# One operand of VectorE's long operations moved to PSUM in a graph network kernel

### What is the reference?

```python
# 1: weights with a softmax over incoming and one over outgoing edges
norm = sqrt(softmax_by(edge_weight, dst) * softmax_by(edge_weight, src))
x += segment_sum(norm[:, None] * h[src], dst)
# 2: two rounds of attention by cosine, with a softmax over each node's edges
for b in beta:
    nh = h / max(norm(h), eps)
    e = b * sum(nh[src] * nh[dst])
    h = relu(segment_sum(h[src] * softmax_by(e, dst)[:, None], dst))
x += h
# 3: one matrix per edge type (16), summed over edges
x += segment_sum(h[src] @ weight[edge_type_16], dst)
# 4: one matrix per edge type (32), the mean over edges, and a term of the node itself
x += segment_sum(h[src] @ w[edge_type_32], dst) / max(degree, 1) + h @ self_weight + bias
```

### What does the change do?

Operands that VectorE's long operations read from SBUF are put into PSUM: the node numbers for the one-hots (copied there ahead of each pass), the factors of EDGE's messages (copied there for each group), the exponentials of AGNN's messages (ScalarE writes them twice, to PSUM and to SBUF), the dot products and the group maxima. To make room, the spread scores of AGNN have one buffer of two banks in place of two. The sums by source node take bfloat16 one-hots and the exponentials as three bfloat16 parts, in pieces of 13 columns (before: 4) and 4 turns (before: 2). The diff, cut to its core:

```diff
         assert self.ends[0] > 1
-        self.piece = max(c for c in range(1, 7) if self.cols % c == 0)
+        self.piece = max(c for c in range(1, 14) if self.cols % c == 0)
         slots = self.lanes * self.cols
...
-        o = COLS + 2 * PC * P
-        low_hot = weights[0:LANES, COLS:o].rearrange("p (s c n) -> p s c n", s=2, c=PC)
-        high_exp = weights[0:LANES, o:o + 2 * PC * NB].rearrange("p (s c n) -> p s c n", s=2, c=PC)
+        o = TURNS * (PC * P // 2)
+        low_hot = pd[:, 0:o].bitcast(BF16).rearrange("p (s c n) -> p s c n", s=TURNS, c=PC)
+        even = PC * 3 * NB + PC * 3 * NB % 2
+        parted = pd[:, o:o + TURNS * even // 2].bitcast(BF16).rearrange("p (s m) -> p s m", s=TURNS)
+        o += TURNS * even // 2
+        assert o + 2 * PC * NB <= NI * FIELDS
+        exp_3 = Z[:, COLS:COLS + 3 * COLS // 2].bitcast(BF16).rearrange("p (k c) -> p k c", k=3)
         low_c, high_c = hot_c, bin_c
...
         prod = sb("prod", [P, 2, ITEMS, D])
-        dot = sb("dot", [P, 2, ITEMS])
-        gmax = sb("gmax", [P, 2, ITEMS])
         run = sb("run", [P, RING * ITEMS], BF16)
...
         pbig, prow, p_max, p_sum = ps[:, 0:4, :], ps[:, 4:6, :], ps[:, 6, :], ps[:, 7, :]
-        p_v = pbig.rearrange("p (s a) c -> p s a c", s=2)
+        p_v = pbig[:, 0:2, :]
+        numbers_2, numbers_7 = ps[:, 2, 0:P], ps[:, 7, 0:P]
+        dot = ps[:, 2, P:P + 2 * ITEMS].rearrange("p (s j) -> p s j", s=2)
+        gmax = ps[:, 2, P + 2 * ITEMS:P + 4 * ITEMS].rearrange("p (s j) -> p s j", s=2)
+        p_factor = ps[:, 7, P:P + 3 * ITEMS].rearrange("p (s j) -> p s j", s=3)
+        p_exp = ps[:, 3, 0:2 * ITEMS].rearrange("p (s j) -> p s j", s=2)
         HALF = ITEMS // 2
...
         p_items = p_sum
+        high_hot = pbig.rearrange("p (s a) c -> p s (a c)", s=2)[:, :, 0:PC * NB].rearrange("p s (c b) -> p s c b", c=PC)
+        iota_ps = ps[:, 6, 0:P]
         node_sums = ps[:, 0:pl.banks, :].rearrange("p a c -> p (a c)")
...
                 sp.wait_ge(scattered[s], pl.stages * 16 * CH)
+            sp.wait_ge(out_summed, 1)
             sp.dma_start(pd[:, 0:NI * FIELDS], bins_dst.rearrange("(p n) f -> p (n f)", p=P)).then_inc(bins_loaded_d, 16)
...
                     act.wait_ge(summed, done(e + at.g - 2))
-                    nc.scalar.activation(msg[:, at.two, :, D], shifted[:, at.two, :], ACT.Exp).then_inc(exp_made, 1)
+                    nc.scalar.activation(p_exp[:, at.two, :], shifted[:, at.two, :], ACT.Exp).then_inc(exp_made, 1)
+                    nc.scalar.activation(msg[:, at.two, :, D], shifted[:, at.two, :], ACT.Exp).then_inc(mass_made, 1)
...
             link(v.tensor_copy(low_c, tmp_i))
-
+            rest = tmp_i.bitcast(F32)
+            link(v.tensor_copy(exp_3[:, 0, :], out_exp))
+            link(v.tensor_tensor(rest, out_exp, exp_3[:, 0, :], ALU.subtract))
+            link(v.tensor_copy(exp_3[:, 1, :], rest))
+            link(v.tensor_tensor(exp_3[:, 2, :], rest, exp_3[:, 1, :], ALU.subtract))
+            dve.wait_ge(pads_stored, 16)
+            dve.wait_ge(iota_spread, 1)
...
                 dve.wait_ge(piece_used, at.g + 1)
-                v.tensor_tensor(high_exp[:, at.slot, :, :], iota[0:LANES, 0:NB].unsqueeze(1).to_broadcast([LANES, PC, NB]),
-                                high_c[:, cols].unsqueeze(2).to_broadcast([LANES, PC, NB]), ALU.is_equal).then_inc(high_made, 1)
-                v.tensor_tensor(low_hot[:, at.slot, :, :], iota[0:LANES, 0:P].unsqueeze(1).to_broadcast([LANES, PC, P]),
-                                low_c[:, cols].unsqueeze(2).to_broadcast([LANES, PC, P]), ALU.is_equal)
+                v.tensor_tensor(high_hot[:, at.two, :, :], iota_ps[:, 0:NB].unsqueeze(1).to_broadcast([P, PC, NB]),
+                                high_c[:, cols].unsqueeze(2).to_broadcast([P, PC, NB]), ALU.is_equal).then_inc(high_made, 1)
+                v.tensor_tensor(low_hot[:, at.slot, :, :], iota_ps[:, 0:P].unsqueeze(1).to_broadcast([P, PC, P]),
+                                low_c[:, cols].unsqueeze(2).to_broadcast([P, PC, P]), ALU.is_equal)
                 dve.wait_ge(high_made, at.g + 1)
-                v.tensor_tensor(high_exp[:, at.slot, :, :], high_exp[:, at.slot, :, :],
-                                out_exp[:, cols].unsqueeze(2).to_broadcast([LANES, PC, NB]), ALU.mult).then_inc(piece_made, 1)
-
-            run_pass(dve, [(0, piece)], count=COLS // PC, ring=2)
+                v.tensor_tensor(parted[:, at.slot, 0:PC * 3 * NB].rearrange("p (c k b) -> p c k b", c=PC, k=3),
+                                high_hot[:, at.two, :, :].unsqueeze(2).to_broadcast([P, PC, 3, NB]),
+                                exp_3[:, :, cols].rearrange("p k c -> p c k").unsqueeze(3).to_broadcast([P, PC, 3, NB]),
+                                ALU.mult).then_inc(piece_made, 1)
+
+            run_pass(dve, [(0, piece)], count=COLS // PC, ring=TURNS)
             dve.wait_ge(out_summed, 1)
             link(v.tensor_copy(out_sum[:, :], p_sum[:, 0:NB]))
+            for k in range(1, 3):
+                link(v.tensor_tensor(out_sum[:, :], p_sum[:, k * NB:(k + 1) * NB], out_sum[:, :], ALU.add))
             v.memset(x_sb[:, :, :], 0.0).then_inc(x_cleared, 1)
...
                 e, own = ps_.every, ps_.own
+                link(v.tensor_copy(numbers_2 if ps_.softmax else numbers_7, iota[:, 0:P]))
...
                     nodes = items(ps_.local, at).unsqueeze(2).to_broadcast([P, ITEMS, P])
-                    every = iota[:, 0:P].unsqueeze(1).to_broadcast([P, ITEMS, P])
+                    every = (numbers_2 if ps_.softmax else numbers_7).unsqueeze(1).to_broadcast([P, ITEMS, P])
                     if ps_.softmax:
...
                         v.tensor_tensor(hot_d[:, at.three, :, :], every, nodes, ALU.is_equal).then_inc(hot_f_direct, 1)
+                    if ps_.kind == EDGE:
+                        v.tensor_copy(p_factor[:, at.three, :], items(pdf[:, :, 3], at)).then_inc(factor_kept, 1)
...
                     v.reduce_max(gmax[:, at.two, :].rearrange("p (a j) -> p a j", a=2),
-                                 p_v[:, at.two, :, 0:HALF * P].rearrange("p a (j e) -> p a j e", j=HALF), AX).then_inc(group_max, 1)
+                                 p_v[:, :, 0:HALF * P].rearrange("p a (j e) -> p a j e", j=HALF), AX).then_inc(group_max, 1)
...
                         dve.wait_ge(exp_made, done(own + at.g))
-                        to, factor = msg[:, at.two, :, :], msg[:, at.two, :, D]
+                        to, factor = msg[:, at.two, :, :], p_exp[:, at.two, :]
                     else:
...
                         dve.wait_ge(summed, done(e + at.g - 3))
-                        to, factor = msg_d[:, at.three, :, :], items(pdf[:, :, 3], at)
+                        to, factor = msg_d[:, at.three, :, :], p_factor[:, at.three, :]
+                        dve.wait_ge(factor_kept, done(at.g))
                         v.tensor_copy(to[:, :, D], items(pdf[:, :, 2], at))
...
                 last.then_inc(local_kept, 1)
+            dve.wait_ge(local_kept, LOCAL_TURNS)
             work(p_edge)
...
             build(1)
+            dve.wait_ge(self_added, done(NB - 1))
             work(p_plain[1])
...
-            pe.sem_inc(piece_used, 2)
-
-            mm(p_sum[:, 0:NB], ones[:, :], zeros[:, 0:NB], start=True, stop=False)
+            pe.sem_inc(piece_used, TURNS)
+            mm(iota_ps, ones[0:1, :], iota[0:1, 0:P], start=True, stop=True).then_inc(iota_spread, 1)
+
+            mm(p_sum[:, 0:3 * NB], zeros[0:1, :], iota[0:1, 0:3 * NB], start=True, stop=False)
...
                 for c in range(PC):
-                    last = mm(p_sum[:, 0:NB], low_hot[:, at.slot, c, :], high_exp[:, at.slot, c, :], start=False, stop=False)
+                    last = mm(p_sum[:, 0:3 * NB], low_hot[:, at.slot, c, :], parted[:, at.slot, c * 3 * NB:(c + 1) * 3 * NB],
+                              start=False, stop=False)
                 last.then_inc(piece_used, 1)
-            run_pass(pe, [(0, sum_piece)], count=COLS // PC, ring=2)
-            mm(p_sum[:, 0:NB], ones[:, :], zeros[:, 0:NB], start=False, stop=True).then_inc(out_summed, 1)
+            run_pass(pe, [(0, sum_piece)], count=COLS // PC, ring=TURNS)
+            mm(p_sum[:, 0:3 * NB], zeros[0:1, :], iota[0:1, 0:3 * NB], start=False, stop=True).then_inc(out_summed, 1)
...
                     pe.wait_ge(pen_made, done(own + at.g))
-                    pe.wait_ge(group_max, done(own + at.g - 2))
+                    pe.wait_ge(group_max, done(own + at.g - 1))
                     pe.wait_ge(scored_b, done(own + at.g))
                     for a in range(2):
-                        mm(p_v[:, at.two, a, 0:HALF * P], less_ident_b[:, :], pen_t[:, at.slot, a * HALF * P:(a + 1) * HALF * P],
+                        mm(p_v[:, a, 0:HALF * P], less_ident_b[:, :], pen_t[:, at.slot, a * HALF * P:(a + 1) * HALF * P],
                            start=True, stop=False)
                         for j in range(HALF):
```

(14 more changed lines are left out.)

### Where does the old version spend its time?

How to read it: one execution, slowest core, us unless ns; L and a number is a source line. 1 busy time by engine, 2 the same in 40 slices (tenths; PEclk the granted TensorE clock), 3 DMA queues, 4 the chain that set the end, 5 groups by cost and what they waited for, 6 DMA issues and landing times.

```text
span 16469.5 us, 155115 instructions
## 1 busy us (share of the span) xinstructions
PE 7391.1 (45%) x35558; PEld 6499.5 (39%) x35607; DVE 5547.9 (34%) x12738; ACT 2329.5 (14%) x5674; POOL 9973.1 (61%) x9933
## 2 busy tenths in 40 slices
PE   0059101332333666666656666666333334433333
PEld 0059101322223555555545555554233333332332
DVE  5777100111113555555545555555111112111111
ACT  0000000000001333333323333333000001100000
POOL 2688776666664555555545555553666664576666
PEclk9999999999999999999999999999555556555555
DMA  0000001111112111111211111113111113211111
GB/s 27 4 4 4 16 5 33 22 22 22 22 22 27 35 36 38 35 35 36 34 38 36 35 38 35 35 35 81 23 23 23 23 23 92 68 23 23 23 23 24
DMA packets 419638, 497.29 MB, mean 30 GB/s; under 512 B 226548, under 2 KB 236276, under 8 KB 407508
## 3 DMA queue, kind: packets, MB, share of 16 engines
q0 software_dynamic: 317504, 279.59, 9.8%
q1 hardware_dynamic: 87782, 212.48, 3.9%
q10 hardware_dynamic: 14316, 4.81, 0.1%
HBM read 395.89 MB, written 94.54 MB: 30 GB/s over the span
## 4 chain that ended last, share of the span: by engine, by line
POOL 26%; another core or an unknown queue 25%; issue 20%; DVE 19%; DVEq 5%; PE 3%; DMA 1%; POOLq 0%; ACT 0%; SPq 0%; ACTq 0%
POOL Z L540 16%; POOL bins_dst L525 10%; DVE pay_d L997 4%; DVE gmax L947 3%; DVEq L997 3%; DVE Z L925 2%; PE ps L1215 2%; DVE dot L938 2%; DVE prod L933 2%; DVE Z L985 1%; PE ps L1243 1%; DVE run L957 1%; DVEq L346 1%; DVE pay_d L985 0%
## 5 line engine op out<-in xcount | busy, mean ns | idle before, releaser
L540 POOL DMA_INDIRECT Z<-table,idx x4986 | 4901.7, 983 | 3787.5 <-DVE Z L985 1806.2
L1215 PE MATMUL ps<-Z,pay_d 128*128 128x65 f32 x6648 | 1583.7, 418 | 3174.1 <-DVE pay_d L928 1197.9
L928 DVE TENSOR_TENSOR pay_d<-iota,pd 128x768 f32<-128x768 f32 x831 | 785.8, 957 | 6259.4 <-remote 5092.1
L1215 PEld LDWEIGHTS ps<-Z,pay_d 128*128 128x128 f32 x6648 | 1476.1, 328 | 3284.5 <-issue 3283.9
L525 POOL DMA_INDIRECT bins_dst<-slot_d x1612 | 1800.9, 1117 | 776.9 <-issue 490.8
L540 POOL DMA_INDIRECT Z<-table_b,idx x1662 | 1629.9, 981 | 937.3 <-issue 687.8
L540 POOL DMA_INDIRECT Z<-table_a,idx x1662 | 1624.9, 978 | 893.9 <-issue 638.6
L1203 PE MATMUL ps<-Z 128*128 128x65 f32 x6648 | 1563.5, 422 | 438.5 <-DVE Z L985 390.3
L1203 PEld LDWEIGHTS ps<-Z 128*128 128x128 f32 x6648 | 1459.5, 329 | 543.0 <-DVE Z L985 421.8
L1171 PE MATMUL ps<-pay_d,Z 128*128 x6648 | 1543.0, 421 | 149.3 <-ACT Z L596 98.4
L1171 PEld LDWEIGHTS ps<-pay_d,Z 128*128 128x128 f32 x6648 | 1481.7, 331 | 220.8 <-issue 220.2
(11 more groups left out here) (195 smaller groups left out, 6727.3 us busy)
## 6 DMA issues: line engine op xcount, KB each, us to landing
pay_d<-locals_ SPq DMA_DIRECT2D x92, 1152.0 KB
Z<-table,idx POOLq DMA_INDIRECT x4986
table_b<-pay_d SPq DMA_DIRECT2D x196, 256.0 KB, 3.6
Z<-table_a,idx POOLq DMA_INDIRECT x1662
Z<-table_b,idx POOLq DMA_INDIRECT x1662
bins_dst<-slot_d POOLq DMA_INDIRECT x1612
table_a<-pay_d SPq DMA_DIRECT2D x98, 256.0 KB, 2.1
slot_d<-pay_d SPq DMA_DIRECT2D x62, 91.0 KB
```

The costliest lines, as they stand in the source:

```text
L540: nc.gpsimd.indirect_dma_start(rows[:, at.slot, j, 0:width], None, ps_.table, bass.IndirectOffsetOnAxis(ap=idx[:, at.slot, j:j + 1], axis= ...
L928: v.tensor_tensor(hot_d[:, at.three, :, :], every, nodes, ALU.is_equal).then_inc(hot_f_direct, 1)
L1215: last = mm(node_sums[:, bass.ds(place_at(at, j), ROW)], hot_d[:, at.three, j, :], given, start=False, stop=False)
```

### How fast was the old version?

| | us |
|---|---|
| time, median of 3 | 16461.18 (16460.87 to 16469.72) |
| the profiled execution | 16471.29, span 16469.5 |
| busy PE / PEld / DVE / ACT / POOL | 7391.1 / 6499.5 / 5547.9 / 2329.5 / 9973.1 |
| L525 POOL scatters, x1612 | 1800.9, mean 1117 ns |
| L540 POOL gathers of EDGE and AGNN, x4986 | 4901.7, mean 983 ns |
| L540 POOL gathers of PLAIN, x1662 and x1662 | 1624.9 and 1629.9, mean 978 and 981 ns |
| L928 DVE one-hots of EDGE and PLAIN, x831 | 785.8, mean 957 ns |
| L925 DVE one-hots of AGNN, x554 | 533.2, mean 963 ns |
| L947 DVE maxima, reading PSUM, x554 | 527.6, mean 952 ns |
| L985 DVE messages of AGNN, x554, and of EDGE, x277 | 305.9 and 153.0, mean 552 ns each |

### What happened to the run time?

Run time went up by 2.2%.

| | median us | ratio to before, 95% interval |
|---|---|---|
| before | 16466.17 (16460.87 to 16469.72, 8 runs) | |
| after | 16825.16 (16821.3 to 16833.35, 8 runs) | 1.0219 [1.0208, 1.023] |

The kernel became 2.2% slower, 359 us. The profiled execution after has a span of 16830.3 us, 360.8 us over that of before. First the page of the changed kernel: its span, and the chain that ended last, by engine.

What follows compares the result with a forecast made beforehand. POOL's scatters, and its gathers in the EDGE and PLAIN passes, were taken to bound most of the kernel. Gains of 165 + 135 + 10 = 310 us from 16461 gave about 16150 us, range 15980 to 16320 us.

Steps and rivals of the forecast that it cites:

- POOL waits only for operations whose operands both lie in SBUF: Scatters and gathers: POOL's indirect DMAs wait only for such DVE operations; the change removes this wait from all long ones.
- The shorter matmuls of the pieces change nothing more, since the scatters end last: Sums by source node: shorter matmuls there gain nothing beyond the scatters' 165 us, because the scatters end after the pieces.
- 165 us from faster scatters: Scatters beside the sums: 405 take 522 us in place of 688, so the last scatter ends about 165 us earlier.
- 135 us from faster gathers in the EDGE and PLAIN passes: Gathers of three passes: about 70 or 65 us less busy time each, two thirds counted, 45 us each, 135 us.
- 10 us from the AGNN passes: Both AGNN passes: faster gathers buy little; single score buffer costs nothing, second exponential is off the chain; 10 us gain.
- two more operations on AGNN's chain for 310 us: AGNN's DVE chain: 0.28 us operations in 554 groups, only the scatters' gain comes, about 16606 us; chance of slower 0.09.

### Why was the prediction wrong?

The forecast was 16150 us, a gain of 310 us, with a range of 15980 to 16320 us; the kernel took 16825 us. The main cause: with DVE's operands in PSUM, POOL's indirect scatters run at an undisturbed pace, and at that pace PE starves: it falls to one load or matmul in 1.40 us. The sums by source node, which DVE and PE do in pieces beside the scatters (13 columns each, 4 before) and which took 688 us before, then last from 1031 to 2948 us, and everything behind them starts 360 us later. Five runs bear on it. With those sums alone put back as they were, the kernel took 16439.28 us, where the old one took 16388.23 us on the same occasion. With one operand of each of DVE's operations for the sums in PSUM, and the rest as before, the old kernel became 3.5% slower (16957.57 us). With these operands back in SBUF, the changed kernel came to 1.0077 of the old one. With the operands in PSUM, but POOL slowed to one scatter in 2.0 us, PE ran at full speed and the ratio was 1.0107. And shorter loops on PE did not help (1.0288). Scatters at 1.71, 2.01 and 2.30 us left PE free; at 1.33 to 1.34 us, on the average, it starved, in float32 and in bfloat16.

- **"POOL waits only for operations whose operands both lie in SBUF": right.** The gathers of the changed kernel take 943 ns on the average, where they took 978 to 983, and among the first, fast pieces a scatter takes 0.96 us in place of 1.40. The Trainium skill, "SBUF — State Buffer", section "Who interferes with whom", says that a DVE instruction with two SBUF inputs contends with a GpSimd instruction that reads SBUF, and that one with at most one, outside the two-port performance modes, does not contend with GpSimd; this trace agrees, with the 0.96 and 1.40 us.
- **"The shorter matmuls of the pieces change nothing more, since the scatters end last": this is the step that failed.** It took the scatters as the end of the stage whatever happened beside them. After the change the last scatter starts at 2589 us and the pieces end at 2948 us. I looked at what DVE took from POOL, and not at what a faster POOL would take from PE. POOL's wait for DVE had been a brake, and PE lived by it. The same section of the Trainium skill says "PE and ACT never wait on anyone", of SBUF's ports. PE did stand idle here, with a load or matmul only every 1.40 us on the average; for which resource, no run here shows.
- **165 us from faster scatters: 59 us came.** Beside the sums they sped up from one in 1.71 to one in 1.33 us, where 1.29 was forecast. But PE's slow stretch now lasts to the last scatter, and in it many scatters are longer than the 0.96 us among the fast pieces: of 1,050 between 1100 and 2550 us 305 take 1.10 us, and 79 take 1.79 us, 70 of these beside DVE's operations. That a starving PE is what lengthens them is not shown. So the later ones lost some of the gain: the 634 that start after 1701 us come every 1.40 us, where 1.29 had been the pace there before. The last one starts at 2588.6 in place of 2647.3 us.
- **135 us from faster gathers in the EDGE and PLAIN passes: nothing came.** The busy time fell as expected, by 57 and 62 us in the two PLAIN passes, but POOL's waits grew by 57 and 64 us. POOL was not what bounds them, though it had the largest busy share. With the sums put back and the rest of the change kept, the kernel took 1.0031 [1.0019, 1.0042] of the old one: the rest is worth nothing, and costs some 50 us on that occasion. The EDGE pass became longer: from its first gather to the store of the next table it took 2543 us against 2523 us in the first two profiles, and 2533 us on the second occasion, against 2482 us in a kernel with the old passes. It has a copy of factors more for each group, 160 ns of DVE time; that this copy is the cause was not tested.
- **10 us from the AGNN passes: a few came, as the argument had it.** The single buffer of spread scores and the second exponential cost nothing to speak of: from table to table the first AGNN pass takes 3094 us, 3100 before, and 3082 against 3086 us on the second occasion.
- The way in which I thought it might end slower, two more operations on AGNN's chain for 310 us, was not the one either: the loss lies ahead of all the passes.

Open is what resource PE and the indirect DMAs share, and at which pace between 1.34 and 1.71 us it begins. The onset is not at once: the first seven pieces and most of the eighth ran freely for 34 us beside scatters of 1.26 us. The traces rule out two simple answers. The 16 DMA engines were far from full in the slow stretch (a busy share of 0.03 to 0.04, 4 to 5 GB/s), and between 1100 and 2580 us the trace has no packet of the queues that load instructions. That the passes are held back by the same thing was not tested.

### What carries over to other kernels?

Before you free an engine of a wait, ask what it will do with the time, and who shares something with it: a wait can be the brake that lets a third engine run. Where an engine's share of busy time is high, look whether a faster instruction of it shortens the stage or only lengthens the wait behind it; here 35 to 40 ns less for each of 8,310 gathers brought nothing: in the first two profiles everything from the first gather on took 13,805 us, and 13,804 before. And try the smallest piece of such a change alone first: three operands moved to PSUM showed the whole effect.

### What did the runs show of the hardware?

- Indirect DMAs issued by POOL back to back, one in 1.26 to 1.40 us, can bring PE down to one load or matmul in 1.40 us: 26 in 36.4 us in bfloat16, 16 in 22.4 us in float32. Normal are 13 loads and 13 matmuls in 1.8 us (bfloat16). Where single steps can be seen, they are multiples of 0.70 us and do not follow the scatters' starts. In the three kernels that starved it began at about 1065 us (changed kernel), 1038 us (the changed kernel with loops of 4 columns) and 1022 us (old kernel with PSUM operands), and did not end while scatters ran.
- It outlasts its cause: the last scatter ended at 2589.6, 2588.0 and 2580.3 us in these three, and PE was fast again only at about 2616, 2611 and 2606 us, 23 to 27 us later, in the changed kernel in the middle of a piece. In the second of them no DMA packet at all ran between 2589 and 2612 us. So at least there PE's steps are not collisions with transfers: the scatters bring about a state that lasts for a while without them. Why it lasts is not known.
- Single matmuls with idle time of 1.3 to 1.8 us before them stand in the AGNN passes of both kernels too; in the changed one, beside POOL's gathers:

```profile
6003.42 0.31 PE L1215 MATMUL ps<-ident_b,score_b 128*128 128x128 bf16 x1
6003.74 0.94 POOL L553 DMA_INDIRECT Z<-table,idx  x1 [0.30 <-issue]
6005.04 0.27 PE L1215 MATMUL ps<-ident_b,score_b 128*128 128x128 bf16 x1 [1.31 <-issue]
6007.13 0.27 PE L1215 MATMUL ps<-ident_b,score_b 128*128 128x128 bf16 x1 [1.82 <-issue]
```

- A starving PE can look quick: in float32 its records showed a burst of 1.94 us, while the engine that waited for it came on 21 us later, and in bfloat16 with 4 columns 0.68 us, while DVE came on about 10 us later. Where DVE's idle time is put down to "remote" or "issue", it pays to look at which engine it should have been.
